# Adding the causal mask in VectorE's maximum instead of in a matmul with the identity

**Profiler page.** One profiled execution on the slowest core, in us unless ns is written; L12 is line 12 of the kernel. 1 busy time (PEld: TensorE's weight loads), 2 busy tenths in 40 slices (PEclk: granted clock), 3 DMA queues, 4 the chain that ended last, 5 costly groups with the idle time before them and its releaser, 6 DMA issues.

```text
span 793.6 us, 14397 instructions
## 1 busy us (share of the span) xinstructions
PE 686.8 (87%) x4020; PEld 567.8 (72%) x4020; DVE 642.4 (81%) x1914; ACT 357.2 (45%) x1214; POOL 246.9 (31%) x327
## 2 busy tenths in 40 slices
PE   3165975879999999999999999999999999998986
PEld 0065763667787777777787878787877777787765
DVE  5899557457888888888888888888888888888774
ACT  1122123544646464646464646464646464645331
POOL 1666011122333333333333232323232323233222
PEclk9655686989999999999999999999999999999998
DMA  7442000110000000000000000000000000000001
GB/s 236 156 119 95 1 0 1 34 34 0 17 18 18 17 18 18 17 18 17 19 15 20 15 20 15 20 15 20 17 17 21 14 21 14 21 16 21 14 8 26
DMA packets 23316, 23.83 MB, mean 30 GB/s; under 512 B 2736, under 2 KB 20928, under 8 KB 23232
## 3 DMA queue, kind: packets, MB, share of 16 engines
q1 hardware_dynamic: 23296, 23.59, 9.9%
HBM read 18.78 MB, written 4.80 MB: 30 GB/s over the span
## 4 chain that ended last, share of the span: by engine, by line
PE 61%; DVE 18%; issue 9%; ACT 6%; POOL 2%; DMA 1%; DVEq 1%; SPq 0%; POOLq 0%; ACTq 0%
PE ps L513 18%; PE ps L515 16%; PE ps L514 16%; DVE pT_l L1452 2%; PE ps L682 2%; ACT probs L1010 2%; DMA both<-in_L_wmod_dram 1%; DVE nmax L1442 1%; PE ps L544 1%; PE ps L704 1%; PE ps L666 1%; ACT hf L972 1%; POOL rs L455 1%; PE ps L760 1%; DVE prod L1539 1%
## 5 line engine op out<-in xcount | busy, mean ns | idle before, releaser
L513 PE MATMUL ps<-wgu_h,fh 128*128 128x512 f32 x320 | 134.9, 421 | 0.3 <-DVE shared L1530 0.3
L515 PE MATMUL ps<-wgu_h,fl 128*128 128x512 f32 x320 | 127.3, 398 | 0.0
L514 PE MATMUL ps<-wgu_l,fh 128*128 128x512 f32 x320 | 126.9, 397 | 0.0
L1010 ACT ACTIVATE probs<-ps,nmax 128x130 f32<-128x130 f32 x256 | 90.7, 369 | 52.6 <-DVE nmax L1442 52.6
L1047 ACT ACTIVATE both<-ps 128x256 f32<-128x256 f32 x160 | 59.1, 379 | 69.0 <-PE ps L515 69.0
L1539 DVE SCALAR_TENSOR_TENSOR prod<-both,w,ps 128x128 f32<-128x128 f32 x256 | 77.5, 344 | 9.9
L466 POOL TENSOR_TENSOR both<-both,prod 128x256 f32<-128x256 f32 x64 | 47.1, 736 | 107.3 <-DVE prod L1539 107.3
L1526 DVE SCALAR_TENSOR_TENSOR both<-both,ps 128x256 f32<-128x256 f32 x160 | 66.0, 412 | 7.8 <-ACT both L1047 5.2
L515 PEld LDWEIGHTS ps<-wgu_h,fl 128*128 128x128 f32 x320 | 60.8, 190 | 14.0
L513 PEld LDWEIGHTS ps<-wgu_h,fh 128*128 128x128 f32 x320 | 61.1, 191 | 9.7 <-DVE prod L1539 0.6
L514 PEld LDWEIGHTS ps<-wgu_l,fh 128*128 128x128 f32 x320 | 61.3, 192 | 8.0
(11 more groups left out here) (272 smaller groups left out, 2026.9 us busy)
## 6 DMA issues: line engine op xcount, KB each, us to landing
x<-in_L_attn_x_dram SPq DMA_DIRECT2D x4, 1024.0 KB, 7.8
out_dram<-x SPq DMA_DIRECT2D x32, 128.0 KB, 1.7
gate_a<-gates SPq DMA_DIRECT2D x16, 128.0 KB, 2.9
gate_f<-gates SPq DMA_DIRECT2D x16, 128.0 KB, 3.1
both<-in_L_wmod_dram SPq DMA_DIRECT2D x3, 512.0 KB, 7.2
both<-in_L_attn_Wo_dram SPq DMA_DIRECT2D x4, 256.0 KB, 3.8
both<-in_L_ffn_w_gate_dram SPq DMA_DIRECT2D x2, 512.0 KB, 3.7
both<-in_L_ffn_w_up_dram SPq DMA_DIRECT2D x2, 512.0 KB, 3.8
```

The costliest lines, as they stand in the source:

```text
L513: pe.matmul(out_, lh, rh, start=start, stop=False, **kw)
L514: pe.matmul(out_, lh, rl, start=False, stop=False, **kw)
L515: return pe.matmul(out_, ll, rh, start=False, stop=stop, **kw)
L1010: ins = act.activation(probs[:, h, :], ps[:, A0 + g % 3, NK * s:NK * s + NK], ACT.Exp, bias=nmax[:, h:h + 1], accum_out=psums[:, h:h + 1])
```

**Old kernel.**

| | before |
|---|---|
| median of 3 runs, lowest | 796.37 us, 792.91 us |
| span of the profiled execution | 793.6 us |
| TensorE (PE) busy | 686.8 us, 87% |
| VectorE (DVE) busy | 642.4 us, 81% |
| ScalarE (ACT) busy | 357.2 us, 45% |
| GpSimd (POOL) busy | 246.9 us, 31% |
| chain that ended last | PE 61%, DVE 18%, issue 9%, ACT 6% |

**Task.**

```python
scores = (einsum('bhqd,bhkd->bhqk', q_sem, k_sem2) + einsum('bhqd,bhkd->bhqk', q_geo, k_geo2)) / sqrt(32)
scores = scores * exp(logit_scale)[None, :, None, None]
mask = k_pos[None, :] <= pos[:, None]
scores = where(mask[None, None], scores, NEG_INF)
probs = softmax(scores, axis=-1)
out = einsum('bhqk,bhkd->bhqd', probs, v2)
```

**Patch.** The matmul of the identity with the mask is gone, with its two bf16 constants. In place of one reduction over both heads of a group, VectorE runs one short copy, which holds the wait, and then one fused instruction for each head. It forms minus (score plus mask), writes that to `probs` in SBUF, and leaves the row's minimum, which is the negated maximum, in `nmax`. ScalarE takes the exponential in place from `probs`, with a scale of -1, so it reads the PSUM bank no more. TensorE therefore waits for `nmax_ready` and no longer for `exp_done` before it writes the bank again.

```diff
@@ def project(b), TensorE
-                    pe.wait_ge(S["exp_done"], 8 * b)
+                    pe.wait_ge(S["nmax_ready"], 8 * b)
@@ def scores(b, g), TensorE
                 if g >= 3:
-                    pe.wait_ge(S["exp_done"], 8 * b + g - 2)
+                    pe.wait_ge(S["nmax_ready"], 8 * b + g - 2)
                 o = ps[:, A0 + g % 3, 0:2 * NK].rearrange("p (s k) -> p s k", k=NK)
-                pe.matmul(o, id16[:], mask16[:], start=True, stop=False)
-                mm3(o, qT_h[:, g, :], qT_l[:, g, :], kT_h[:, g // 4], kT_l[:, g // 4], False, True
+                mm3(o, qT_h[:, g, :], qT_l[:, g, :], kT_h[:, g // 4], kT_l[:, g // 4], True, True
                     ).then_inc(S["s_ps"], 1)
@@ def exps(b, g), ScalarE
-                    ins = act.activation(probs[:, h, :], ps[:, A0 + g % 3, NK * s:NK * s + NK], ACT.Exp,
-                                         bias=nmax[:, h:h + 1], accum_out=psums[:, h:h + 1])
+                    ins = act.activation(probs[:, h, :], probs[:, h, :], ACT.Exp, bias=nmax[:, h:h + 1],
+                                         scale=-1.0, accum_out=psums[:, h:h + 1])
@@ def maxima(b, g), VectorE
                 ve.wait_ge(S["s_ps"], 8 * b + g + 1)
-                ve.tensor_reduce(nmax[:, 2 * g:2 * g + 2],
-                                 ps[:, A0 + g % 3, 0:2 * NK].rearrange("p (s k) -> p s k", k=NK), X, ALU.max,
-                                 negate=True).then_inc(S["nmax_ready"], 1)
+                ve.tensor_copy(beat[:, 2 + g:3 + g], beat[:, 0:1])
+                for s in range(2):
+                    h = 2 * g + s
+                    ins = ve.tensor_tensor_reduce(probs[:, h, :], ps[:, A0 + g % 3, NK * s:NK * s + NK], hide[:],
+                                                  -1.0, BIG, ALU.add, ALU.min, accum_out=nmax[:, h:h + 1])
+                ins.then_inc(S["nmax_ready"], 1)
```

More of the change, by code:

```diff
@@ L27 @@
 TAKEN = -3.0e38
+BIG = 3.0e38
 C_ID = 0
@@ L96, in build @@
         kpz_l = sb("kpz_l", [P, B, 2, 2, NP], F32R)
-        id16 = sb("id16", [P, P], BF16)
-        mask16 = sb("mask16", [P, 2, NK], BF16)
+        hide = sb("hide", [P, NK])
         mhalf = sb("mhalf", [P, NT])
@@ L146, in build @@
         bst = sb("bst", [P, 6])
-        beat = sb("beat", [P, 2])
+        beat = sb("beat", [P, 10])
         leps = sb("leps", [P, 1])
@@ L1215, in _ @@
             ve.wait_ge(S["mask_ld"], 16)
-            ve.tensor_copy(mask16[:], mask_f.rearrange("p (a k) -> p a k", a=2))
+            ve.tensor_copy(hide[:], mask_f[:, 0:NK]).then_inc(S["mask_done"], 1)
             ve.wait_ge(S["tab_ld"], 16)
-            ve.tensor_copy(id16[:], ident).then_inc(S["mask_done"], 1)
             ve.memset(take[:], TAKEN)
```

**Forecast.** TensorE and VectorE were both taken as nearly full (95.71 and 87.35 us busy of 100). VectorE's 1.2 us less TensorE's 0.6 gave +0.6 us per image, about 10 us: 806 us, range 787 to 826.

**After the run.** The edit cost 0.57% of the run time.

The changed kernel took 798.85 us (median of 5, 798.44 to 801.08) against 795.84 us for the kernel before. The ratio is 1.0057, with a 95% interval of 1.0037 to 1.0076: a small, clear loss, 4.5 us of 795.84 by the ratio, 3.0 us by the medians. One of the five runs of the kernel before took 1676.08 us and does not count in the ratio.

The account below looks back on a forecast made before the run.

Parts of the forecast that it names:

- The size of the fused instruction: VectorE's work per score group: two fused instructions 0.61 us, copy 0.1; from about 0.4 to 0.7 us, 2.5 us per image.
- Half of VectorE's addition reaches the end: Steady loop: of the 2.5 us per image added on VectorE, half, 1.2 us, was counted as lengthening the kernel.
- TensorE gives back 0.6 us per image: Steady loop: removing the mask's matmuls frees 1.0 us of TensorE per image; 61% chain share, so about 0.6 us counted.
- The ends of the kernel: First and last images: no term of their own; the steady loop's net +0.6 us per image gave about 10 us.
- The banks freed earlier: PSUM banks come free before the exponentials; score matmuls hardly wait for a bank in the steady loop, so nothing was counted.

**Why the prediction had the direction right and the size wrong.**

The forecast was 806 us, 10 us slower, from 787 to 826 us. The direction held and the time lies in the range, but the loss was 3.0 us by the medians (4.5 us by the ratio of 1.0057), less than half of the forecast.

**The main cause.** Removing the mask's matmul helps, and the fused VectorE work takes the help back at one place of the loop. With the matmul left out and nothing in its place, the kernel took 790.01 us and the loop's period, the time of one image in the steady loop, fell from 39.50 to 39.08 us. With the fused instructions it is 39.63 us. With the fused instructions and the matmul both in, it is 39.61 us. So TensorE's saving is worth 0.42 us per image alone and nothing beside the new VectorE work. The place is the exponentials of the fourth of an image's eight score groups. Counted from the same instruction of each image, they began at 22.73 us before, when ScalarE waited there for TensorE, at 22.32 us without the mask, and at 22.78 us in the changed kernel, when it waits for the fourth maximum. Behind that, the two exponentials take 0.10 us longer, as they now read SBUF (0.79 against 0.69 us to ScalarE's next instruction), and TensorE waits 0.39 us for that chain. The loop accounts for about half of the loss; the other half lies ahead of image 2, where TensorE was granted a lower clock.

**The size of the fused instruction: this is the step that failed.** Two products with a PSUM operand took 0.61 us, and the forecast took that for the two fused instructions, with 0.1 us for the copy: 0.4 to 0.7 us a group, 2.5 us per image, 40 us in all. A group took 0.49 us, two times 0.21 and 0.06 for the copy, against 0.34 for the reduction: 1.2 us per image. VectorE's busy time rose by 11.9 us in the whole kernel. A like shape on the same engine was no stand-in for another operation. With 1.2 us in place of 2.5 the forecast's own sum, half of it less 0.6 us for TensorE, would have come to no change, so the right direction was in part luck.

**Half of VectorE's addition reaches the end.** This guess was about right in size, without a reason that the runs bear out. Against the kernel without the mask's matmul, whose VectorE work is the old one, the period grew by 39.63 - 39.08 = 0.55 us for 1.2 us of added work. About 0.45 us of it is the later start of the fourth exponentials, and 0.10 us is ScalarE's slower reading from SBUF, for which the forecast has no term.

**TensorE gives back 0.6 us per image.** It was taken from TensorE's share of the chain of waits, and added to the other term as if each stood alone. Alone the matmul was worth 0.42 us, and beside the fused instructions nothing: the two engines meet in one wait of ScalarE, where only the later counts. (That 0.55 - 0.42 gives the 0.13 us by which the period did grow follows from how the two were measured and confirms nothing.)

**The ends of the kernel.** The forecast took all 16 images as steady. About half of the loss lies ahead of the third: in the traces the changed kernel was 1.5 us behind there, of 3.3 us at the end. TensorE waits often in the first two images, and in the traced runs its granted clock from 120 to 200 us was 0.70 and 0.87 in two halves, against 0.83 and 0.91 before. With filling matmuls there, which raised the clock in both kernels, the changed one took 795.53 us and the kernel before 793.86 us, 1.7 us apart in place of 3.0; with runs that scatter by some us, that share is rough. The Trainium skill ("TensorE: Matmul & The Clock Gate", part 1, "What's actually happening") says that "the default state is throttled, and activity releases the throttle"; the filling agrees, with the mean granted clock of the changed kernel at 0.939 in place of 0.923. Why the changed kernel starts at a lower clock stays open.

**The banks freed earlier.** Nothing was counted for it, as the score matmuls hardly wait for a bank in the steady loop. The trace before agrees: from 300 to 700 us the 80 matmuls that write a bank first came after 1.7 us of idle time in all. Over the whole kernel, and so mostly at its ends, TensorE waited there 13.3 us for ScalarE's exponentials before, and 11.9 us for VectorE's maximum in the changed kernel. No run isolates what that was worth.

**What to carry to other kernels.**

Moving work from a full engine to another that is nearly full pays only if the second engine's order has slack at the place where the loop decides; look there for the wait that comes second, and how soon behind. Count also what the change does to a third engine that reads the result: here two exponentials from SBUF instead of PSUM cost 0.10 us per image on the same path. Take the gain out alone, and then beside the cost: 0.42 and 0 us per image for the same matmul show at once that the terms don't add. Price an operation that the trace doesn't have by a bracket of rows, not by the one of like shape.

**What the runs showed of the hardware.**

The fused add and minimum over 128x130, with one operand in PSUM and one in SBUF, starts every 0.21 us, more often than the product with a pointer scalar (two in 0.61 us at 128x128), though it is followed by a read of its accumulator (82 ns).

ScalarE's exponential takes longer from SBUF than from PSUM, 393 against 369 ns in mean, and one starts every 0.39 instead of 0.35 us. For the first three groups of an image that was hidden, as ScalarE still waited 0.18 us for the fourth maximum; for the fourth it was not, and its pair delayed ScalarE's next instruction by 0.79 instead of 0.69 us.

Part of VectorE's delay disappeared in a wait that was there already. Timeline of the changed kernel:

```profile
446.66 1.91 POOL L448 TENSOR_TENSOR probs<-probs,rinv 128x1024 f32<-128x1024 f32 x1
...
447.25 1.59 DVE L1490 TENSOR_TENSOR fl<-both,fh 128x256 fp32r<-128x256 f32 x1
```

And of the kernel before:

```profile
444.27 1.90 POOL L448 TENSOR_TENSOR probs<-probs,rinv 128x1024 f32<-128x1024 f32 x1
...
444.62 1.83 DVE L1489 TENSOR_TENSOR fl<-both,fh 128x256 fp32r<-128x256 f32 x1
```

VectorE's subtraction ends 0.27 to 0.28 us after GpSimd's product in both: started later, it took 1.59 instead of 1.83 us. That is a part of why VectorE's busy time rose by only 11.9 us, where 16 images at 1.2 us make 19. The Trainium skill ("SBUF — State Buffer", "SBUF: two separate sides") calls the port pair that the two engines share "an exclusive lock, not a bandwidth split", also for a VectorE instruction with two SBUF inputs against a GpSimd one that reads SBUF; the rows agree.

The same loop had periods of 39.54 to 39.63 us in different traces, and a kernel whose code was the same in every run spread over 8.7 us (793.59 to 802.24), longer where the mean granted clock was lower (0.932 to 0.919). Differences of half a per cent in a kernel that scatters so need many runs.
